# Layer-norm statistics of two tiles in one VectorE instruction, with a new order of the work on POOL, ACT, DVE and PE

**Trace summary.** One profiled execution on the slowest core, in us unless ns is written; L12 is line 12 of the kernel. 1 busy time (PEld: TensorE's weight loads), 2 busy tenths in 40 slices (PEclk: granted clock), 3 DMA queues, 4 the chain that ended last, 5 costly groups with the idle time before them and its releaser, 6 DMA issues.

```text
span 907.7 us, 31202 instructions
## 1 busy us (share of the span) xinstructions
PE 799.0 (88%) x11121; PEld 574.9 (63%) x11121; DVE 789.6 (87%) x2486; ACT 629.4 (69%) x1484; POOL 516.7 (57%) x922
## 2 busy tenths in 40 slices
PE   3778999998999999999999999999999999997764
PEld 1445666666676766666666666666666676665542
DVE  5667899998999999999999999999999999997742
ACT  2546777777777777777777777777777777765431
POOL 4234465665666656666665665666666665654421
PEclk9989999999999999999999999999999999998875
DMA  2000000000011111000001111000001110000000
GB/s 65 20 18 18 19 18 20 13 21 22 22 25 24 26 24 25 12 23 22 22 24 25 25 25 25 16 19 24 22 22 25 25 25 19 14 16 22 7 6 12
DMA packets 59290, 19.36 MB, mean 21 GB/s; under 512 B 40896, under 2 KB 59136, under 8 KB 59136
## 3 DMA queue, kind: packets, MB, share of 16 engines
q1 hardware_dynamic: 58560, 17.10, 8.0%
q10 hardware_dynamic: 576, 0.26, 0.1%
HBM read 5.27 MB, written 4.19 MB: 10 GB/s over the span
## 4 chain that ended last, share of the span: by engine, by line
PE 52%; DVE 18%; issue 14%; POOL 4%; ACT 0%; POOLq 0%; DVEq 0%; ACTq 0%
PE ps_s L1079 10%; PE ps_m L1079 8%; PE ps_g L1079 8%; PE ps_x L1079 6%; PE ps_pt L1181 6%; PE ps_u L1079 5%; PE ps_a L1079 4%; DVE mx L819 4%; PE ps_x L1239 3%; DVE f_hu L742 2%; DVE f_bn L719 1%; DVE y_in L971 1%; PE ps_u L1232 1%; DVE o_n L993 1%; DVE o_n L982 1%
## 5 line engine op out<-in xcount | busy, mean ns | idle before, releaser
L445 POOL TENSOR_TENSOR f_hs<-f_h,h_inv 128x704 f32<-128x704 f32 x64 | 88.8, 1388 | 113.9 <-DVE h_inv L907 113.9
L453 POOL TENSOR_TENSOR f_hq<-f_hr,h_short 128x352 f32<-128x352 f32 x128 | 102.7, 812 | 51.2 <-DVE f_hr L745 51.0
L1079 PEld LDWEIGHTS ps_x<-wd_t,f_ht 128*128 128x128 f32 x768 | 105.8, 201 | 27.6 <-issue 12.4
L1079 PE MATMUL ps_x<-wd_t,f_ht 128*128 128x128 f32 x768 | 116.4, 290 | 4.1 <-ACT f_ht L497 4.1
L1079 PE MATMUL ps_g<-wgu_t,f_xt 128*128 128x352 f32 x256 | 102.7, 483 | 2.5 <-ACT f_xt L497 0.9
L428 POOL TENSOR_TENSOR f_xs<-f_xn,x_inv 128x256 f32<-128x256 f32 x64 | 54.8, 856 | 82.4 <-DVE x_inv L891 82.4
L1079 PE MATMUL ps_u<-wgu_t,f_xt 128*128 128x352 f32 x256 | 98.2, 465 | 0.1
L1239 PE MATMUL ps_x<-ident,f_hq 128*128 128x128 f32 x384 | 68.7, 290 | 33.2 <-POOL f_hq L453 14.1
L819 DVE TENSOR_REDUCE mx<-ps_s 128x8 f32<-128x512 f32 x128 | 82.4, 686 | 12.2 <-PE ps_s L1079 12.1
L563 ACT ACTIVATE f_hlift<-f_hs 128x704 bf16<-128x704 f32 x64 | 50.6, 791 | 55.4 <-POOL f_hs L445 55.4
L497 ACT ACTIVATE probs_t<-ps_pt 128x512 f32<-128x512 f32 x128 | 76.3, 596 | 13.3 <-PE ps_pt L1181 13.3
(11 more groups left out here) (164 smaller groups left out, 2087.0 us busy)
## 6 DMA issues: line engine op xcount, KB each, us to landing
v_win<-v_s SPq DMA_DIRECT2D x448, 16.0 KB, 1.8
x_ln<-in_L_attn_a_x_dram SPq DMA_DIRECT2D x32, 128.0 KB, 2.3
out_dram<-y_out SPq DMA_DIRECT2D x32, 128.0 KB, 2.1
v_win<-v_s SPq DMA_DIRECT2D x64, 8.0 KB, 1.8
ffn_raw<-in_L_ffn_w_down_dram SPq DMA_DIRECT2D x1, 176.0 KB, 2.6
ffn_raw<-in_L_ffn_w_gate_dram SPq DMA_DIRECT2D x2, 64.0 KB, 3.1
ffn_raw<-in_L_ffn_w_up_dram SPq DMA_DIRECT2D x2, 64.0 KB, 2.5
w_raw<-in_L_attn_a_wq_w_dram ACTq DMA_DIRECT2D x1, 64.0 KB, 2.1
```

Of the source, the lines that this page charges most:

```text
L445: pool.tensor_tensor(f_hs[:, c].rearrange("p (b k) -> p b k", k=FP4_BLOCK), f_h[:, c].rearrange("p i (b k) -> p (i b) k", k=FP4_BLOCK), h_ ...
L453: pool.tensor_tensor(f_hq[:, c, i, 0:FF].rearrange("p (b k) -> p b k", k=FP4_BLOCK), f_hr[:, c, i * FF:i * FF + FF].rearrange("p (b k) -> ...
L1079: return pe.matmul(out, lhsT, rhs, start=start, stop=stop, skip_group_check=True)
```

**Old kernel.**

| what | before |
|---|---|
| time, median of 3 runs | 912.27 us |
| profiled execution: time, span | 909.51 us, 907.7 us |
| mean granted TensorE clock, share of full speed | 0.97 |
| PE busy | 799.0 us (88%) |
| DVE busy | 789.6 us (87%) |
| ACT busy | 629.4 us (69%) |
| POOL busy | 516.7 us (57%) |

**Reference program.**

```python
def _layernorm(x, axis=-1, eps=1e-05):
    m = jnp.mean(x, axis=axis, keepdims=True)
    v = jnp.var(x, axis=axis, keepdims=True)
    return (x - m) / jnp.sqrt(v + eps)

x = x + attn_a(_layernorm(x), ...)   # 16 heads of 8, window of 32, rmsnorm of q and k, softmax
x = x + ffn(_layernorm(x), ...)      # 128 -> 352 -> 128; x, h and weights quantised to FP4 in blocks of 16
x = x + attn_b(_layernorm(x), ...)   # one head of 128, causal
x = x + ffn(_layernorm(x), ...)      # the same weights
```

**Change tried.** Both tiles' rows are given to one `bn_stats` with the tiles interleaved element by element, as `p d i`. The instruction keeps count, mean and sum of squared deviations apart for elements at even and at odd places, so that its six outputs are three for either tile. The `bn_aggr` pair goes, and so does the step between the two. POOL takes the variance from the third output with a multiplication by 1/128. The lists of POOL, ACT, DVE and PE are put in another order, some entries across the border of the turn; the entries themselves, their operands and their waits are otherwise the same. The diff is cut to the statistics and the lists of POOL, DVE and PE; the list of ACT is reordered in the same manner.

```diff
-            def rstd(T, s, lag, mv, ve, nm, rstd, nb):
-
-                T.wait(done[s.format("aggr")], lag)
+            def rstd(T, s, lag, bn, ve, nm, rstd, nb):
+
+                T.wait(done[s.format("stats")], lag)
                 T.wait(done[s.format("xn")], lag + 1)
-                pool.tensor_tensor(ve, mv[:, :, 1], ln_eps[:], ALU.add).then_inc(done[s.format("ve")], 1)
-                pool.tensor_tensor(nm, ln_zero[:], mv[:, :, 0], ALU.subtract)
+                pool.tensor_scalar(ve, bn[:, :, 2], 1.0 / D, LN_EPS, ALU.mult, ALU.add).then_inc(done[s.format("ve")], 1)
+                pool.tensor_tensor(nm, ln_zero[:], bn[:, :, 1], ALU.subtract)
                 T.wait(done[s.format("ve")], lag)
                 pool.tensor_tensor(rstd, ve, minus_half[:], ALU.pow).then_inc(done[s.format("rstd")], 1)
                 T.wait(done[s.format("rstd")], lag)
                 pool.tensor_tensor(nb, nm, rstd, ALU.mult).then_inc(done[s.format("nb")], 1)
...
             def turn(T):
-                TE, T1, T2 = T.later(-1), T.later(1), T.later(2)
-                if T1.on(LAG_A1): a_rstd_nb(T1)
+                TL, TE, T1, T2 = T.later(-2), T.later(-1), T.later(1), T.later(2)
                 if T2.on(LAG_A1): x_biased(T2)
-                if T1.on(LAG_A1): head_weights(T1)
-                if T2.on(LAG_A1): weights_scaled(T2)
-                if T2.on(LAG_F[0]): h_quantised(T2, 0, 0)
-                if T2.on(LAG_F[0]): h_quantised(T2, 0, 1)
-                if T2.on(LAG_A1): weights_quantised(T2)
-                if T2.on(LAG_F[1]): h_scaled(T2, 1)
-                if TE.on(LAG_A1): triangle_mask(TE)
-                if T1.on(LAG_F[0]): f_rstd_nb(T1, 0)
-                if T1.on(LAG_A1): window_masks(T1)
+                if T1.on(LAG_F[1]): f_rstd_nb(T1, 1)
                 if T1.on(LAG_F[0]): x_scaled(T1, 0)
                 if T2.on(LAG_F[1]): h_quantised(T2, 1, 0)
+                if T1.on(LAG_A1): head_weights(T1)
                 if T1.on(LAG_F[0]): x_quantised(T1, 0)
-                if T1.on(LAG_F[1]): f_rstd_nb(T1, 1)
+                if T1.on(LAG_A1): window_masks(T1)
+                if T1.on(LAG_B): b_rstd_nb(T1)
                 if T2.on(LAG_F[1]): h_quantised(T2, 1, 1)
-                if T1.on(LAG_B): b_rstd_nb(T1)
                 if T1.on(LAG_F[1]): x_scaled(T1, 1)
                 if T1.on(LAG_F[1]): x_quantised(T1, 1)
+                if T2.on(LAG_A1): weights_quantised(T2)
                 if T1.on(LAG_F[0]): h_scaled(T1, 0)
                 if T1.on(LAG_A1): qk_normed(T1)
+                if T1.on(LAG_F[0]): h_quantised(T1, 0, 0)
+                if T.on(LAG_A1): a_rstd_nb(T)
+                if T1.on(LAG_F[0]): h_quantised(T1, 0, 1)
+                if T1.on(LAG_F[1]): h_scaled(T1, 1)
+                if T.on(LAG_F[0]): f_rstd_nb(T, 0)
+                if T2.on(LAG_A1): triangle_mask(T2)
+                if T1.on(LAG_A1): weights_scaled(T1)
...
-            def stats(T, s, lag, x, bn, mv, vec, steps, event, per=1):
+            def stats(T, s, lag, x, bn, event, per=1):
                 if event:
                     T.wait(done[event], lag, per)
                 T.wait(done[s.format("nb")], lag + 1)
-                for i in range(TILES):
-                    z = dve.bn_stats(bn[:, i], x[:, i])
-                z.then_inc(done[vec], 1)
-                T.wait(done[vec], lag, len(steps), steps.index("stats") + 1)
-                for i in range(TILES):
-                    z = dve.bn_aggr(mv[:, i], bn[:, i])
-                z.then_inc(done[s.format("aggr")], 1)
+                dve.bn_stats(bn.rearrange("p i k -> p (i k)"), x.rearrange("p i d -> p d i")).then_inc(done[s.format("stats")], 1)
             def a_stats(T):
                 q = T.seq(LAG_A1)
                 dve.wait_ge(done[f"x_loaded_{q % X_RING}"], 16 * (q // X_RING + 1))
-                stats(T, "a_{}", LAG_A1, x_ln[:, q % X_RING], a_bn, a_mv, "a1_vec", A1_STEPS, None)
+                stats(T, "a_{}", LAG_A1, x_ln[:, q % X_RING], a_bn[:], None)
             def f_stats(T, c):
-                stats(T, "f_{}_%d" % c, LAG_F[c], y_in[:, c, T.seq(LAG_F[c]) % Y_RING], f_bn[:, c], f_mv[:, c], f"f_vec_{c}", F_STEPS,
+                stats(T, "f_{}_%d" % c, LAG_F[c], y_in[:, c, T.seq(LAG_F[c]) % Y_RING], f_bn[:, c],
                       ("y1", "y3")[c], (1, TILES)[c])
...
             def turn(T):
-                TE, T1, T2 = T.later(-1), T.later(1), T.later(2)
-                if T2.on(LAG_F[0]): h_inverse(T2, 0)
-                if T2.on(LAG_A1): root_y(T2, 1)
-                if T1.on(LAG_A1): a_stats(T1)
-                if T2.on(LAG_F[1]): gate(T2, 1, 0)
-                if T2.on(LAG_F[1]): h(T2, 1, 0)
-                if T2.on(LAG_B): b_max(T2)
-                if T2.on(LAG_F[0]): h_up(T2, 0)
-                if T2.on(LAG_F[1]): gate(T2, 1, 1)
-                if T2.on(LAG_A2): o_sums(T2)
+                TL, TE, T1, T2 = T.later(-2), T.later(-1), T.later(1), T.later(2)
                 if T2.on(LAG_A2): o_normed(T2)
                 if T2.on(LAG_A2): o_bad_found(T2)
-                if T2.on(LAG_F[0]): h_round(T2, 0)
                 if T2.on(LAG_A2): o_guarded(T2)
-                if T2.on(LAG_F[1]): h(T2, 1, 1)
-                if T2.on(LAG_A1): weight_scales(T2)
                 if T2.on(LAG_F[1]): h_max(T2, 1)
                 if T2.on(LAG_B): b_sums(T2)
+                if T2.on(LAG_A1): weight_scales(T2)
                 if T2.on(LAG_F[1]): h_scales(T2, 1)
                 if T2.on(LAG_F[1]): h_inverse(T2, 1)
                 if T2.on(LAG_A2): a_residual(T2)
                 if T1.on(LAG_F[0]): f_stats(T1, 0)
                 if T2.on(LAG_B): b_residual(T2)
                 if T1.on(LAG_A2): smax(T1, 0, 0)
+                if T1.on(LAG_F[1]): f_stats(T1, 1)
                 if T1.on(LAG_A2): smax(T1, 0, 1)
+                if T1.on(LAG_A2): smax_part1(T1, 0)
+                if T1.on(LAG_A2): smax_part2(T1, 0)
+                if T1.on(LAG_A1): weights_centred(T1)
                 if T2.on(LAG_F[0]): f_residual(T2, 0, 0)
-                if T1.on(LAG_A2): smax_part1(T1, 0)
-                if T1.on(LAG_A1): weights_centred(T1)
-                if T1.on(LAG_A1): head_masks(T1)
-                if T2.on(LAG_F[1]): h_up(T2, 1)
-                if T1.on(LAG_A2): smax_part2(T1, 0)
                 if T1.on(LAG_F[0]): x_max(T1, 0)
                 if T1.on(LAG_F[0]): x_scales(T1, 0)
+                if T2.on(LAG_F[1]): h_up(T2, 1)
                 if T1.on(LAG_F[0]): x_inverse(T1, 0)
+                if T2.on(LAG_F[1]): h_round(T2, 1)
                 if T2.on(LAG_A1): weights_up(T2)
-                if T2.on(LAG_F[1]): h_round(T2, 1)
+                if T1.on(LAG_A1): qk_clip(T1)
+                if T2.on(LAG_F[0]): f_residual(T2, 0, 1)
+                if T1.on(LAG_A1): head_masks(T1)
                 if T2.on(LAG_A1): weights_round(T2)
-                if T1.on(LAG_F[1]): f_stats(T1, 1)
-                if T1.on(LAG_A1): qk_clip(T1)
+                if T1.on(LAG_B): b_stats(T1)
                 if T1.on(LAG_F[0]): x_up(T1, 0)
                 if T1.on(LAG_F[0]): x_round(T1, 0)
-                if T2.on(LAG_F[0]): f_residual(T2, 0, 1)
+                if T1.on(LAG_A2): smax(T1, 1, 0)
+                if T1.on(LAG_F[1]): x_max(T1, 1)
+                if T1.on(LAG_A2): smax(T1, 1, 1)
+                if T1.on(LAG_F[1]): x_scales(T1, 1)
+                if T1.on(LAG_A2): smax_part1(T1, 1)
+                if T1.on(LAG_A2): smax_part2(T1, 1)
                 if T1.on(LAG_A1): ms_sum(T1)
-                if T1.on(LAG_A2): smax(T1, 1, 0)
-                if T1.on(LAG_A2): smax(T1, 1, 1)
-                if T1.on(LAG_B): b_stats(T1)
-                if T1.on(LAG_A2): smax_part1(T1, 1)
+                if T1.on(LAG_F[1]): x_inverse(T1, 1)
                 if T1.on(LAG_A1): ms_eps(T1)
-                if T1.on(LAG_A2): smax_part2(T1, 1)
-                if T1.on(LAG_F[1]): x_max(T1, 1)
+                if T2.on(LAG_F[1]): f_residual(T2, 1, 0)
                 if T1.on(LAG_F[0]): gate(T1, 0, 0)
-                if T1.on(LAG_F[1]): x_scales(T1, 1)
                 if T1.on(LAG_A1): seed(T1)
-                if T1.on(LAG_F[1]): x_inverse(T1, 1)
+                if T1.on(LAG_F[0]): h(T1, 0, 0)
                 if T1.on(LAG_A1): root_a(T1, 0)
-                if T2.on(LAG_F[1]): f_residual(T2, 1, 0)
-                if T1.on(LAG_F[0]): h(T1, 0, 0)
+                if T1.on(LAG_F[1]): x_up(T1, 1)
                 if T1.on(LAG_A1): root_b(T1, 0)
+                if T1.on(LAG_F[1]): x_round(T1, 1)
                 if T1.on(LAG_A1): root_c(T1)
-                if T1.on(LAG_F[1]): x_up(T1, 1)
+                if T1.on(LAG_F[0]): gate(T1, 0, 1)
                 if T1.on(LAG_A1): root_y(T1, 0)
-                if T1.on(LAG_F[1]): x_round(T1, 1)
-                if T1.on(LAG_F[0]): gate(T1, 0, 1)
                 if T1.on(LAG_F[0]): h(T1, 0, 1)
                 if T1.on(LAG_A1): root_a(T1, 1)
                 if T1.on(LAG_F[0]): h_max(T1, 0)
```

(137 more changed lines are left out.)

**Outcome.** Slower: a run takes 3.2% more time than it did.

The changed kernel takes 942.89 us (median of 4 runs, 933.99 to 947.86) beside 911.91 us before (median of 4 runs): a ratio of 1.032, 95% interval 1.0283 to 1.0357. It is slower, and 942.89 us lies outside the predicted range of 864 to 904 us.

A forecast was written before the change was run, and what follows sets the result against it. A closed PE and DVE loop set the 25.39 us turn; shortened, it leaves PE's own 23.9 us as floor, some 24.4 with gaps. Saving 1.0 us over 32 sequences takes 32 us off 912: 880 us, range 864 to 904.

The forecast's parts named there:

- PE's own work becomes the floor: Steady turn: the shortened loop would allow 23.5 us, below PE's own 23.9; with unclosed gaps, some 24.4 us expected.
- The loop and its 25.39 us: Steady stretch: a closed loop sets the turn, 16.97 us of PE without a gap plus 8.42 us of DVE chain.
- The statistics: DVE, four places a turn: 0.90 us of bn_stats and bn_aggr replaced by one 0.41 us instruction, 1.9 us less work.
- The DVE part 1.8 us shorter: DVE chain from o_sums to smax_part2: h_round, h_up and smaller entries leave, statistics change; at least 1.8 us shorter.
- The PE part unchanged: PE from the first shift of the scores to the end of values: gapless 16.97 us, with no change to it forecast.
- The way to the other side that I named: Regrouped lists close another loop through ACT's evacuations or POOL's quantising: 25.9 us a turn, 928 us; chance of slower 0.10.

**Why the prediction was wrong.**

The prediction said: one closed loop of PE and DVE sets the turn of 25.39 us; the statistics take 1.9 us off DVE; the DVE part of the loop, from `o_sums` on DVE to the first shift of the scores on PE, gets 1.8 us shorter; the PE part, from that shift to the next `o_sums`, stays; so PE's own work becomes the floor and a turn takes 24.4 us, 880 us in all. Measured were 26.19 us a turn and 942.9 us beside 911.9.

The main cause of the loss: the new lists put two DVE instructions just behind a POOL instruction that holds them up, both on the loop. The POOL instruction is `f_hq`, which quantises a tile of h in 0.78 us. `copy_predicated`, which puts zeros in place of bad elements of the attention's output, takes 1.07 us where it took 0.44, and `x_short`, the block scales of the second FFN stage, 0.71 where it took 0.17, each until `f_hq` is over. With two swaps in POOL's list and nothing else, both were short again and the kernel took 920.97 us in place of 942.89: 22 of the 31 us. The swap for `x_short` alone gave 932.01 us and took 0.43 us off the PE part. The swaps also bring the two `f_hq` forward for the matmuls that read them, but these did not wait for them in the changed kernel: they start at 411.73 and 419.93 us, 6.2 and 1.5 us after the `f_hq` that they read. The Trainium skill, in "SBUF — State Buffer", section "Who interferes with whom", says that a DVE instruction with two SBUF inputs, or in a two-port mode, and a GpSimd instruction that reads SBUF exclude each other for the whole of the one that started first. The traces agree for `copy_predicated`, which has two inputs: it started 0.02 us after `f_hq` and ended 0.31 us after its end. `x_short`, which has one, started 0.10 after and ended 0.03 after; that it runs in a two-port mode is shown by no run.

In the turn, the two hold-ups cost 0.18 us of the DVE part and 0.43 of the PE part. Without them the DVE part is 0.87 us shorter than before and the PE part 1.05 longer, so that the new lists gain nothing even then.

Point by point:

- **The loop and its 25.39 us: right as far as tested.** Its two parts are 8.40 and 16.99 us in the median turn. Where a run changed one part alone, the other stayed and the turn followed: with the swap for `x_short` the PE part fell by 0.43 us, the DVE part stayed at 7.71 and the turn fell by 0.45.
- **The statistics: oversized, and worth nothing.** One instruction takes 0.43 us, estimated at 0.41, but the four that it replaces kept DVE busy for 0.72 us, not 0.90, since they overlap: 1.18 us a turn, not 1.9. With the statistics alone the kernel took 912.99 us beside 912.90 (ratio 0.9999, 0.9986 to 1.0012). The step that failed was to let the statistics stand on the loop because they stand between two entries of it in DVE's list. Beside them PE goes from o_transpose through `scores(0, 1)`, which `smax` waits for: DVE's idle time ahead of `smax` rose from 12.2 to 19.6 us.
- **The DVE part 1.8 us shorter: it became 0.69 shorter.** I summed DVE's entries as if nothing else ran in that part. One missing piece is the hold-up of `copy_predicated`. The other is a chain beside DVE: `qk_transpose` on PE, 1.57 us of `k_st` and 0.40 of `q_t` on ACT, then `scores(0, 0)` and `a_project` on PE. With the hold-ups gone DVE idled 0.92 us for `a_project`, and the part was still only 0.87 shorter than before, at 7.53 us.
- **The PE part unchanged: it grew by 1.48 us. This is the step that cost most.** I read the new order for DVE's part and kept PE's 16.97 us. But the new PE list takes `up(1, 1)`, 0.59 us between starts, and one `h_transpose`, 0.33, out of the DVE part, where PE had waits to put them in, into this one. A further 0.43 us is PE waiting for a DVE that `x_short` had made late; the last 0.13 are not accounted for. Of the moved matmuls, what was tried is `up(1, 1)`: put back on top of the two swaps, the PE part fell by 0.21 us (18.04 to 17.83) and the kernel took 917.63 us. The rest of its 0.59 does not come back: PE now waits there for ACT to empty `ps_pt`, the bank of the transposed probabilities. Moving `h_transpose` back was not tried, so that its 0.33 us is a size read from the trace and no more.
- **The way to the other side that I named**, another loop through ACT or POOL at 25.9 us and 928 us, had the right direction and engine. It was not a new loop of dependences, though: no semaphore joins `f_hq` to `copy_predicated` or `x_short`.

What stays open: with the two swaps and `up(1, 1)` put back the median turn is 25.36 us, as before, but the kernel takes 5.6 us more. The traces of the two profiled executions, 8.1 us apart, show where: not in the steady turns but at the start, which the prediction left as it was. From the first `o_sums` to the fourth and from there to the 28th, in the kernel before:

```profile
38.20:112.10 73.90, 60.06 (x917) 39.02 (x917) 53.90 (x168) 45.29 (x109) 29.38 (x56) 0.93 0.08 18
112.10:723.20 611.10, 573.42 (x8329) 418.82 (x8330) 576.57 (x1848) 467.20 (x1104) 383.64 (x672) 1.00 0.09 22
```

With the two swaps and `up(1, 1)` put back (same columns: stretch, length, PE, weight loads, DVE, ACT, POOL, granted clock, DMA share, GB/s):

```profile
40.30:121.20 80.90, 64.82 (x916) 42.19 (x917) 53.03 (x142) 43.94 (x105) 27.91 (x56) 0.85 0.07 16
121.20:733.60 612.40, 580.92 (x8329) 418.42 (x8329) 563.98 (x1560) 457.94 (x1106) 379.30 (x673) 1.00 0.09 22
```

The first three turns take 7.0 us more, at a mean granted clock of 0.85 and not 0.93, and the first `o_sums` comes 2.1 us later; the 24 turns after them differ by 1.3 us, and the rest of the run is 2.3 us shorter. Whether the order of the first turns or the clock there costs this was not tested. By what the runs show, the new lists are no faster than the old ones even without the hold-ups.

**What to carry to other kernels.**

When lists of several engines change at once, cut the turn at two instructions that each turn has and ask of each part, for each engine, which entries went in and which came out; an entry taken from one part stands in another. Work taken from an engine shortens the turn only if nothing beside it ends at about the same time: look at who waits at the next meeting point. Then look at which DVE instructions start while a long POOL instruction runs, and compare their durations with the usual ones: no semaphore shows that wait, only a duration that grew (0.44 to 1.07 us here). A swap of two entries of POOL's list can undo it or just pass it on to the neighbour: with POOL's `a_rstd` put ahead of both `f_hq`, `copy_predicated` was short again, but `o_bad` ahead of it took 0.66 us in place of 0.29.

**What the runs showed of the hardware that was not expected.**

- The hold-up goes both ways. POOL's `a_rstd`, on 2 columns, took 0.69 us in the changed kernel. Put ahead of both `f_hq`, where DVE's two-input rounding of h ran beside it, it took 1.33.
- Not every overlap holds: with `up(1, 1)` put back alone, `o_bad` (a DVE instruction with one input, held up where it ran beside `f_hq`) ran in its usual 0.29 us, from 507.81, while POOL's record of `a_rstd` spans 507.35 to 508.15.
- `bn_stats` over 256 columns of two interleaved tiles, taking an element of one and of the other by turns, 512 bytes apart, takes 428 ns beside 282 for 128 columns in a row: 1.14 ns for each further column, against 1.0 for adjacent columns in this kernel (a reduction takes 409 ns for 256 and 874 for 704). No run has a `bn_stats` over 256 adjacent columns, so what the interleaving costs by itself is not shown.
- The changed kernel's runs spread by 1.5% (933.99 to 947.86 us), and the longer ones have the lower mean granted clock: 0.970, 0.967, 0.961 and 0.956 for 933.99, 941.0, 944.78 and 947.86 us. In the traces of the kernel before and of the changed one the clock is 1.00 through the steady stretch and is at half only near the start and at the end. It can fall in between: with the swap for `x_short` alone the granted clock was 0.50 (1.2 of 2.4 GHz) from 226.5 to 236.0 us. In which stretch it fell in the longer runs of the changed kernel was not recorded. At the same mean clock, 0.967, the changed kernel took 941.0 us and the one with the two swaps 922.09; at 0.961 and 0.960 they took 944.78 and 925.63. So the gain of the swaps is not the clock's.
